# A Mamba and mixture-of-experts layer on one core: the additions of a state split around the turning of a tile, B spread last, more buffers for h and the products

## The edit

TensorE's two matmuls (one for each half of the channels) that add a state are taken apart: half 0 now stands in front of the odd unit's turning of a tile, half 1 behind it. The spread of the next B row moves from the odd unit, behind the turning, to the end of the even unit before, behind up and down. The start of the sum in PSUM (start_states) comes ahead of both. h gets three buffers instead of two and the products hc four instead of two, counted on over the chunks, with the waits loosened to match. The Gelu of the feed-forward net moves from unit 8 to unit 9 of ScalarE's list. In the split of B and C into three bf16 terms the rows are filled in the other order, and the separate bf16 copy and one of VectorE's five operations go.

```diff
--- before.py
+++ after.py
@@ -50,6 +50,8 @@
 NT = NJ * TOPK + NE - 1
 NB = 5
 NW = 3
+NHB = 3
+NC_BUF = 4
 LAG = 20
 EPS = 1e-5
 
@@ -66,7 +68,7 @@
     "C_last": 0, "C_gate": 2, "B_init": 3, "C_squares": 5, "C_norm": 6, "C_route": 9, "C_choose": 10, "C_expo": 10, "C_slots": 11,
     "C_weigh": 12, "C_scatter": 12,
     "E_gather": 22, "E_combine": 28,
-    "F_act": 8, "F_norm": 21,
+    "F_act": 9, "F_norm": 21,
     "A_load": 7, "A_squares": 10, "A_norm": 11, "A_silu": 18, "A_one": 19, "A_gate": 20,
     "A_split": 24, "A_soft": 25, "A_delta": 27, "A_dx": 27, "C_store": 28, "C_rows": 29,
 }
@@ -184,7 +186,6 @@
         bc = [sb(f"bc{q}", [3 * 2 * NS, T], BF16) for q in range(2)]
         bc_full = th_z[0:3 * 2 * NS, 0, :]
         bc_rest = th_z[0:3 * 2 * NS, 1, :]
-        bc_mid = sb("bc_mid", [3 * 2 * NS, T], BF16)
         bc_rest2 = tokens[0:3 * 2 * NS, :, :].rearrange("p j d -> p (j d)")
         dt_raw = work[:, 0:NH, :]
         dt_soft = work[:, NH:, :]
@@ -192,9 +193,9 @@
         dx = [sb(f"dx{q}", [P, NH, T]) for q in range(2)]
 
         decay = sb("decay", [P, ND, NH, T])
-        h = sb("h", [P, 2, NH, T])
+        h = sb("h", [P, NHB, NH, T])
         carry = [sb(f"carry{q}", [P, NS, NH]) for q in range(2)]
-        hc = sb("hc", [P, 2, NH, T])
+        hc = sb("hc", [P, NC_BUF, NH, T])
         c_rows = sb("c_rows", [P, 2, 2 * T])
         c_dram = [nc.dram_tensor(f"c_dram{q}", (NS // 2, 2 * T), F32, kind="Internal").ap() for q in range(2)]
         gated = sb("gated", [P, NH, T])
@@ -552,8 +553,9 @@
                 if n % 2 == 0:
                     pool.wait_ge(c_loaded[m % 2], s.count("B", 16 * NS // 4, 16 * (m // 2 + 1)))
 
-                wait(pool, added, s.count("B", NS, n - 1))
-                pool.tensor_tensor(out=hc[:, n % 2, :, :], in0=h[:, n % 2, :, :],
+                wait(pool, added, s.count("B", NS, n + 1 - NC_BUF))
+                total = s.count("B", NS, n)
+                pool.tensor_tensor(out=hc[:, total % NC_BUF, :, :], in0=h[:, total % NHB, :, :],
                                    in1=c_rows[:, m % 2, n % 2 * T:(n % 2 + 1) * T].unsqueeze(1).to_broadcast([P, NH, T]),
                                    op=ALU.mult).then_inc(hc_ready, 1)
 
@@ -598,7 +600,8 @@
             def keep_carry(s, stage, n):
                 q = s.parity(stage)
                 act.wait_ge(scanned, s.count(stage, NS * NH, (n + 1) * NH))
-                act.activation(carry[q][:, n, :], h[:, n % 2, :, T - 1], ACT.Copy).then_inc(carried, 1)
+                act.activation(carry[q][:, n, :], h[:, s.count(stage, NS, n) % NHB, :, T - 1],
+                               ACT.Copy).then_inc(carried, 1)
 
             def tile_output(s, stage, g):
                 i = tile_at(g, 3)
@@ -820,29 +823,38 @@
                     last = pe.matmul(state_bank[half][:, :], skip_diag[:, half, :], act_x[:, half, :], start=True, stop=False)
                 last.then_inc(y_init, 1)
 
-            def add_state(s, stage, n):
-
+            def add_state(s, k, half):
+
+                if k % 2 == 0:
+                    return
+                if s.has("B") and k > 1:
+                    stage, n = "B", k // 2 - 1
+                elif s.has("C") and k == WHEN["C_last"] + 1:
+                    stage, n = "C", NS - 1
+                else:
+                    return
                 pe.wait_ge(hc_ready, s.count(stage, NS, n + 1))
-                for half in range(NH):
-                    last = pe.matmul(state_bank[half][:, :], ident[:, :], hc[:, n % 2, half, :], start=False,
-                                     stop=(n == NS - 1))
-                last.then_inc(added, 1)
+                add = pe.matmul(state_bank[half][:, :], ident[:, :], hc[:, s.count(stage, NS, n) % NC_BUF, half, :],
+                                start=False, stop=(n == NS - 1))
+                if half == NH - 1:
+                    add.then_inc(added, 1)
 
             def iteration(s):
                 for k in range(UNITS):
+                    if s.has("B") and k == WHEN["B_init"]:
+                        start_states(s)
+                    add_state(s, k, 0)
                     for stage, g in (("tail", k + UNITS), ("D", k)):
                         if s.has(stage):
                             tile_first(s, stage, g)
-                    if s.has("B"):
-                        if k % 2 == 1 and k < UNITS - 1:
-                            spread_b(s, "B", (k + 1) // 2)
+                    add_state(s, k, 1)
                     if s.has("A") and k == UNITS - 1:
                         spread_b(s, "A", 0)
                     for stage, g in (("tail", k + UNITS), ("D", k)):
                         if s.has(stage):
                             tile_second(s, stage, g)
-                    if s.has("C") and k == WHEN["C_last"] + 1:
-                        add_state(s, "C", NS - 1)
+                    if s.has("B") and k % 2 == 0 and k < UNITS - 2:
+                        spread_b(s, "B", k // 2 + 1)
                     if s.has("C"):
                         q = s.parity("C")
                         if k == MISC["C_out"]:
@@ -853,10 +865,6 @@
                                     last = pe.matmul(misc_tok[:, j, :], gated[:, half, j * P:(j + 1) * P],
                                                      w_out[:, half, :], start=(half == 0), stop=(half == NH - 1))
                             last.then_inc(misc_filled, 1)
-                    if s.has("B") and k == WHEN["B_init"]:
-                        start_states(s)
-                    if s.has("B") and k % 2 == 1 and k > 1:
-                        add_state(s, "B", k // 2 - 1)
                     if s.has("C"):
                         q = s.parity("C")
                         if k == MISC["C_T"]:
@@ -997,9 +1005,9 @@
                     dve.wait_ge(u_ready, s.count("B", NS * NH, n * NH + half + 1))
 
                     if half == 0:
-                        wait(dve, carried, s.count("B", NS, n - 1))
-                        wait(dve, hc_ready, s.count("B", NS, n - 1))
-                    dve.tensor_tensor_scan(out=h[:, n % 2, half, :], data0=decay[:, n % ND, half, :], data1=u_bank[:, :],
+                        wait(dve, carried, s.count("B", NS, n + 1 - NHB))
+                        wait(dve, hc_ready, s.count("B", NS, n + 1 - NHB))
+                    dve.tensor_tensor_scan(out=h[:, s.count("B", NS, n) % NHB, half, :], data0=decay[:, n % ND, half, :], data1=u_bank[:, :],
                                            initial=carry[q][:, n, half:half + 1], op0=ALU.mult,
                                            op1=ALU.add).then_inc(scanned, 1)
 
@@ -1169,13 +1177,12 @@
                     dve.wait_ge(bc_ready, s.count("A", 5, 1))
                     dve.tensor_tensor(out=bc_rest, in0=bc_full, in1=bc[q][:, :], op=ALU.subtract).then_inc(rest_ready, 1)
                     dve.wait_ge(rest_ready, s.count("A", 1, 1))
-                    dve.tensor_copy(bc_mid[:, :], bc_rest).then_inc(mid_ready, 1)
+                    dve.tensor_copy(bc[q][0:4 * NS, :], bc_rest[0:4 * NS, :]).then_inc(mid_ready, 1)
                     dve.wait_ge(mid_ready, s.count("A", 1, 1))
-                    dve.tensor_tensor(out=bc_rest2[:, :], in0=bc_rest, in1=bc_mid[:, :],
+                    dve.tensor_tensor(out=bc_rest2[0:2 * NS, :], in0=bc_rest[0:2 * NS, :], in1=bc[q][0:2 * NS, :],
                                       op=ALU.subtract).then_inc(rest2_ready, 1)
-                    dve.tensor_copy(bc[q][2 * NS:4 * NS, :], bc_mid[2 * NS:4 * NS, :]).then_inc(bc_ready, 1)
                     dve.wait_ge(rest2_ready, s.count("A", 1, 1))
-                    dve.tensor_copy(bc[q][4 * NS:6 * NS, :], bc_rest2[4 * NS:6 * NS, :]).then_inc(bc_ready, 3)
+                    dve.tensor_copy(bc[q][0:2 * NS, :], bc_rest2[0:2 * NS, :]).then_inc(bc_ready, 4)
                 if k == WHEN["A_delta"]:
                     dve.wait_ge(soft_ready, s.count("A", 1, 1))
```

## The computation

```python
def step(h, inp):                       # 256 channels x 16 states
    d_t, B_t, C_t, x_t = inp
    dA = jnp.exp(d_t[..., None] * A)
    h = dA * h + (d_t * x_t)[..., None] * B_t[:, None, :]
    y = jnp.einsum('ben,bn->be', h, C_t)
    return (h, y)
...
y = ys.transpose(1, 0, 2) + D_skip * xi
y = y * jax.nn.silu(z)
return y @ out_proj_w
...
for e in range(N_EXPERTS):              # 8 experts, FFN = 512, top 2 chosen
    w_e = jnp.where(sel == e, top_w, 0.0).sum(axis=-1)
    ye = jax.nn.silu(hs @ Wg[e]) * (hs @ Wu[e]) @ Wd[e]
    out = out + w_e[:, None] * ye
...
x = _layernorm(x + mamba_and_moe(x))
x = _layernorm(x + gelu(x @ U1 @ V1 + b1) @ U2 @ V2 + b2)
```

## The kernel as it stood

| | before |
|---|---|
| median of 3 runs, us | 1198.95 (1195.06 to 1199.77) |
| profiled execution, its own time / its span, us | 1197.71 / 1196.0 |
| TensorE busy, share | 936.4 us, 78% |
| VectorE busy, share | 868.8 us, 73% |
| ScalarE busy, share | 533.7 us, 45% |
| GpSimd busy, share | 579.9 us, 48% |
| TensorE's granted clock, mean | 0.916 |

### One profiled run, no edit

How to read it: one execution, slowest core, us unless ns; L and a number is a source line. 1 busy time by engine, 2 the same in 40 slices (tenths; PEclk the granted TensorE clock), 3 DMA queues, 4 the chain that set the end, 5 groups by cost and what they waited for, 6 DMA issues and landing times. The chain is left out here.

```text
span 1196.0 us, 14723 instructions
## 1 busy us (share of the span) xinstructions
PE 936.4 (78%) x4488; PEld 593.2 (50%) x4488; DVE 868.8 (73%) x1265; ACT 533.7 (45%) x1159; POOL 579.9 (48%) x449
## 2 busy tenths in 40 slices
PE   3467667887987999799979897999889878767714
PEld 1022233566555655565646654665556556666501
DVE  2286988888889689969897889888997984333210
ACT  1534534535553546454554555465536433422301
POOL 1164557345664367545664556456744672231041
PEclk9678889999999999899989999999999999998956
DMA  4110113446444445443444435345444463464400
GB/s 117 36 62 36 54 45 129 138 162 204 140 146 155 141 135 191 146 158 126 162 165 162 161 135 188 133 153 181 143 158 155 163 202 124 142 214 152 126 29 9
DMA packets 81536, 160.72 MB, mean 134 GB/s; under 512 B 12337, under 2 KB 55442, under 8 KB 81458
## 3 DMA queue, kind: packets, MB, share of 16 engines
q1 hardware_dynamic: 77362, 151.38, 38.2%
q0 software_dynamic: 4096, 8.40, 2.2%
HBM read 143.35 MB, written 16.38 MB: 134 GB/s over the span
## 5 line engine op out<-in xcount | busy, mean ns | idle before, releaser
L556 POOL TENSOR_TENSOR hc<-h,c_rows 128x1024 f32<-128x1024 f32 x128 | 306.6, 2395 | 310.2 <-DVE h L1002 263.6
L1002 DVE TENSOR_TENSOR_SCAN h<-decay,carry,bank 128x512 f32<-128x512 f32 x256 | 327.5, 1279 | 25.6 <-ACT decay L586 0.9
L827 PE MATMUL bank<-hc,ident 128*128 128x512 f32 x512 | 266.8, 647 | 0.0
L994 DVE TENSOR_TENSOR bank<-dx,bank 128x512 f32<-128x512 f32 x256 | 177.2, 692 | 48.9 <-PE bank L771 40.7
L790 PEld LDWEIGHTS bank<-xsT,w_tile 128*128 128x128 f32 x960 | 130.1, 206 | 117.6 <-issue 108.3
L790 PE MATMUL bank<-xsT,w_tile 128*128 128x128 f32 x960 | 144.7, 298 | 51.7 <-DVE th_gate L1011 38.7
L586 ACT ACTIVATE decay<-delta,a_neg 128x512 f32<-128x512 f32 x256 | 169.4, 713 | 0.4 <-DVE delta L1183 0.3
L1011 DVE SCALAR_TENSOR_TENSOR th_gate<-th_gate,bank 128x512 f32<-128x512 f32 x120 | 81.2, 676 | 107.2 <-ACT th_gate L617 106.3
L617 ACT ACTIVATE th_gate<-bank 128x512 f32<-128x512 f32 x120 | 71.5, 596 | 179.3 <-PE bank L790 178.9
L827 PEld LDWEIGHTS bank<-hc,ident 128*128 128x128 f32 x512 | 105.0, 206 | 82.9 <-issue 76.7
L801 PE MATMUL bank<-xsT,w_tile 128*128 128x128 f32 x960 | 134.5, 286 | 0.0
(11 more groups left out here) (157 smaller groups left out, 1066.5 us busy)
## 6 DMA issues: line engine op xcount, KB each, us to landing
w_tile<-in_L_attn_experts SPq DMA_DIRECT2D x120, 768.0 KB, 4.4
c_rows<-c_dram SPq DMA_DIRECT2D x64, 512.0 KB, 5.1
xs<-xs_dram SPq DMA_DIRECT2D x120, 64.0 KB, 3.9
ys_dram<-ys SPq DMA_DIRECT2D x120, 64.0 KB, 4.1
x_in<-in_L_attn_hidden_states SPq DMA_DIRECT2D x8, 256.0 KB, 2.9
out<-y_out SPq DMA_DIRECT2D x8, 256.0 KB, 2.4
xs_dram<-h SPq DMA_DIRECT2D x2, 960.0 KB, 6.4
xs_dram<-hn,slot POOLq DMA_INDIRECT x64
```

The source lines that it names most:

```text
L556: pool.tensor_tensor(out=hc[:, n % 2, :, :], in0=h[:, n % 2, :, :], in1=c_rows[:, m % 2, n % 2 * T:(n % 2 + 1) * T].unsqueeze(1).to_broadc ...
L827: last = pe.matmul(state_bank[half][:, :], ident[:, :], hc[:, n % 2, half, :], start=False, stop=(n == NS - 1))
L994: dve.tensor_tensor(out=u_bank[:, :], in0=dx[q][:, half, :], in1=b_bank[:, :], op=ALU.mult).then_inc(u_ready, 1)
L1002: dve.tensor_tensor_scan(out=h[:, n % 2, half, :], data0=decay[:, n % ND, half, :], data1=u_bank[:, :], initial=carry[q][:, n, half:half + ...
```

## Timing with the edit

Change in run time: -0.6%.

The changed kernel takes 1190.2 us (median of 4 runs, 1188.8 to 1192.6) against 1197.8 us before (median of the 4 runs beside them): a ratio of 0.994 with an interval of 0.9913 to 0.9968. It is faster, by 0.3 to 0.9%, and far from the 1172 us of the prediction. The profiled execution has a span of 1190.7 us against 1196.0 us.

A forecast was written before the change was run, and what follows sets the result against it. With states and expert tiles together, TensorE was taken to pace about half the time, VectorE's long blocks delaying it in the other half. 1199 - 23 (filled holes) - 4 (VectorE's part, copies included) = 1172 us, range 1154 to 1190.

The forecast's parts named there:

- keeping 55% of the 41.8 us of waits in front of the turning, 23 us, as gain: TensorE's waits for ScalarE to empty the bank, 250 to 1000 us; half an addition put ahead fills them, 23 us gained.
- TensorE paces half of the time: Where states and expert tiles run together: TensorE busy 47.06 of 50 us; in the other half VectorE's long blocks delay it.
- half 1 still covers xsT, so there is no new wait: Behind the turning, the half left there covers ScalarE's xsT, 0.37 us plus about 0.2 handing over; no new gate wait expected.
- the longest of these waits come from the Gelu: On ScalarE, Gelu ahead of the evacuation causes the longest waits before the turning, up to 2.9 us; one unit later removes it.
- VectorE's wait for the logits: VectorE waits 13.7 us for the logits; moving the Gelu from in front of them was to help, with no separate gain.
- spreading B earlier frees VectorE: Spreading B before the turning instead of behind it frees VectorE earlier, against 20.6 us of waits.
- 4 us for this and the copies together: Extra gain counted where VectorE paces: 4 us, 3 us of it from one copy of about 0.4 us in each of eight chunks.
- the third h and the two more products bring nothing: The extra buffers unbind GpSimd, which paces nothing; counted as no gain.
- The way to slower: The spread waits for VectorE's second product, holding up the tile: 0.4 us in half of 128 steps, 26 us lost, 1215 us; slower 0.04.

## Review

### Why the prediction was wrong: a filled hole in front of the turning was counted at half its length and is worth next to nothing while states and tiles run together

**The main cause.** The change was forecast to take 27 us off and took 7.6 us (1197.8 to 1190.2). 23 us were to come from putting half of a state's addition ahead of a tile's turning, where TensorE stood idle. In the steady chunks (the four in the middle of the run, in which states and tiles run together) a hole closed there comes back as a wait for VectorE, and the later turning holds up ScalarE and all that waits for it. So the split costs: with the addition whole again behind the turning, the start of the sum back behind it too, and the rest of the change kept, the kernel took 1184.5 us, and each of its eight runs was faster than all four of the changed kernel. The measured gain comes from the rest: the buffers and the shorter split of B and C alone gave 1191.8 us, the early spread of B with them 1186.8 us, the Gelu one unit later with those 1184.5 us, and the split brought it back up to 1190.2 us. These steps are 2 to 6 us, and the intervals of neighbours overlap; the traces, one of each kernel, bear out two of them, the early spread (7.7 us less over the first three periods of the states) and the split (5.4 us more over four steady chunks, at the same granted clock).

**The step that failed: keeping 55% of the 41.8 us of waits in front of the turning, 23 us, as gain.** With the turning left out of the kernel before altogether, 21.8 us of wait for ScalarE in three steady chunks became 0, and TensorE's wait for VectorE's product at the spread of B went from 2.0 to 25.0 us. A steady chunk shortened by 1.5 us of the 9.0 us that were taken out of it, about what the turning's own matmul had taken; TensorE's holes stayed at 14.6 us before and 15.0 us after. Why they are exchanged so fully is argued from the kernel and not shown by a run: TensorE and VectorE hand the states to each other through one bank for B and one for the product, so neither can run ahead of the other by more than a fraction of a state, and TensorE at 112 busy us and VectorE at 108 of a chunk of 126 are both nearly full, each with its long blocks in other units than the other. The prediction had read the busy shares of a 50 us window as "TensorE paces half of the time", and discounted by that half; a stretch in which TensorE is busy 47 of 50 us need not be one in which its holes can be sold. The Trainium skill, in "Perfetto Trace Analysis", section "Optimization Strategies", advises, when TensorE is idle waiting, to work on those engines that block the critical path. The trace agrees with the stress on the critical path: ScalarE kept TensorE waiting for 21.8 us in three steady chunks, and with that wait gone VectorE kept it waiting for 23.0 us more.

**The step put at nothing: half 1 still covers xsT, so there is no new wait.** This was right where it looked and missed what stood behind. At the gate no wait for xsT appeared in the changed kernel. But the turning now comes about 1 us later in TensorE's order, and ScalarE, which works strictly in order, has xsT (its copy of the turned tile) ahead of the emptying of the bank that all the small products share. ScalarE's idle time in front of xsT rose from 41.8 (only by chance the same number as above) to 88.6 us in three steady chunks, and four small products of a chunk wait for that bank, 0.2 to 0.8 us each, where one did before, 0.9 us. Moving both halves ahead, which makes the turning yet later, took 1233.4 us, with 121.2 us of ScalarE idle there: the delay is the cost, not the taking apart, which left the matmul time of a steady chunk at 112.4 us against 112.5. Also, where a small product already stood between the last product of a tile and the next turning, there had been no hole to fill (at 529.70 us of the kernel before a turning starts straight behind two matmuls of L898), and there the split brought only the delay.

**That the longest of these waits come from the Gelu was half wrong.** In a steady chunk the longest, 2.94 us before and 2.93 us after, stands behind the last step of ScalarE's softplus (a table load of 1.28 us and 1.06 us of work ahead of ys). The Gelu's was 1.65 us. Moving it did remove that hole, and a new one of 2.25 us opened at the same tile: TensorE arrives while VectorE is still ranking the experts and waits for it at the spread. VectorE's wait for the logits, which the prediction expected to shrink, only went from 13.7 to 12.6 us between 250 and 1000 us. The later Gelu did shorten it, and the split gave most of that back, as the logits stand right behind xsT on ScalarE: in three steady chunks it was 8.7 us with whole additions and the Gelu in its old place, 4.1 us with the Gelu later, and 6.8 us with the split as well.

**That spreading B earlier frees VectorE was right, in the wrong place and at too low a price.** VectorE's wait for the spread fell from 20.6 to 2.0 us between 250 and 1000 us. In the steady chunks that changed nothing (504.9 against 504.2 us in four). Its worth is in the first three periods of the states, in which the pipeline fills: with the early spread and whole additions they took 309.3 us, without it 317.0 us, less by 3.0, 2.4 and 2.3 us in turn. The first tile is turned only at about 200 us, in the second of them; what sets the pace there was not taken apart. The prediction had put 4 us for this and the copies together, 3 us of it for the copies; the copy left out took 0.28 us and not 0.4 us, 2.2 us in eight chunks. With the split in, part of the gain is lost again (315.9 us). In that trace the granted clock was lower as well (0.884 against 0.898), and the start of the sum and both halves now stand ahead of the product with the gated output, for which VectorE waits 4.5 us in one place between 65 and 262 us, and nowhere before.

**That the third h and the two more products bring nothing is not decided.** GpSimd's waits for TensorE's additions, 46.1 us before, are down to 3.1 us in the changed kernel. With the buffers and the shorter split of B and C alone they are gone, while GpSimd's wait for VectorE's scans rose from 263.6 to 297.9 us; that kernel came to a ratio of 0.9967 (0.9933 to 1.0001). The buffers alone were not run.

**The way to slower** that was named, the early spread holding up the tile behind a late VectorE, does occur (34.5 us of waits against 10.3). But the early spread alone left the steady chunks at their length, as said, and with the spread put back behind the turning the changed kernel took 1213.3 us. The spread then stood behind the half addition and its wait for GpSimd (21.4 us from 65 to 262 us); the granted clock was lower too (0.895 against 0.913), and how much each of the two cost is open.

### What to carry to other kernels

Before a hole is priced, ask which wait TensorE meets next if it comes there earlier; an experiment that leaves the waiting operation out altogether gives the ceiling in one run, and here it was 1.5 us a chunk for 9.0. When an operation is put ahead of another to fill a hole, follow what the delayed one releases on an in-order engine, down to the buffers that are emptied behind it. Compare whole periods of a pipeline (the same landmark in successive chunks) and the run-in and the end apart: the steady part gained nothing here while the total fell. And look at the granted clock of the same stretches before a few microseconds are put down to an edit.

### What the runs showed of the hardware

VectorE's delta operation (two inputs in SBUF) changed its length by what GpSimd does beside it. Before, it starts together with a multiplication on GpSimd and takes 3.44 us; in the changed kernel GpSimd's multiplication is nearly done when it starts, and it takes 1.61 us:

```profile
607.16 2.35 POOL L556 TENSOR_TENSOR hc<-h,c_rows 128x1024 f32<-128x1024 f32 x1
607.17 3.44 DVE L1183 SCALAR_TENSOR_TENSOR delta<-work 128x1024 f32<-128x1024 f32 x1
```

```profile
603.58 2.36 POOL L558 TENSOR_TENSOR hc<-h,c_rows 128x1024 f32<-128x1024 f32 x1
605.41 1.61 DVE L1190 SCALAR_TENSOR_TENSOR delta<-work 128x1024 f32<-128x1024 f32 x1 [0.90 <-ACT work L720]
```

The shortest of its eight runs before took 1.20 us; 2.34 us of overlap and then 1.1 us make 3.44, and 0.53 us and 1.1 us make 1.61. It looks as if VectorE waited until GpSimd was through. The run of 1.20 us, at 133 us, shows the other order: there VectorE started 0.16 us ahead of GpSimd's multiplication, and that one took 3.25 us instead of 2.35. The Trainium skill says so in "SBUF — State Buffer", section "SBUF: two separate sides": the port pair that the two share is an exclusive lock, and the later one is fully blocked. The trace agrees, with the numbers above. Over a steady chunk this makes 1.8 of the 3 us by which VectorE was less busy (108.5 to 105.5), and even that did not shorten the chunk.

TensorE's granted clock differed by a few hundredths between chunks of one execution and between kernels, and showed in the matmul time: a chunk of the changed kernel at 0.934 had 114.0 us of matmuls, its neighbours at 0.96 had 111.0 to 112.2 us for the same products.
